# A two-layer graph network on one core: splitting in place, a deeper ring of loads, and a rewritten closing stage

### Which function is being tuned?

```
h1  = relu(adj @ (x  @ W1) + b1)
h2  = relu(adj @ (h1 @ W2) + b2)
out = layernorm(x + h2)          # over the 128 features, eps 1e-5
```

### What does the change do?

The kernel is rewritten:

- `a_lo` is written over the raw chunk, in one ring of 9 slots; `a_hi` keeps 4. A load waits for the matmuls of the chunk nine before (`a_used`) and no longer for `a_lo`.
- One chunk of the four in each closing row (block column 14, first half) is not split: it enters TensorE as raw float32 against an unrounded copy `z_raw`, two float32 matmuls of 512 columns in the place of six.
- `side`, which holds `x`, gets the layer-2 parts and the second bias added to it. In the closing stage ScalarE copies it into PSUM (`seed`) and the matmuls go on adding there; VectorE then takes the maximum with `x` (`x_again`, loaded during the last row), which is relu(sum + b2) + x. GpSimd is not used, and the pass of ScalarE for bias and relu is gone.
- Statistics are two `bn_stats` of 256 interleaved elements a row in the place of four of 128 and four `bn_aggr`.
- The lags of the closing stage are shorter (`normalise` runs 3 rows behind), and all loops are unrolled.

```diff
-RING = 4
+RAW = 9
+HI = 4
...
+        base_of_raw = base_of_y + 4 * size
+        a_lo = sb("a_lo", [P, RAW, HALF, BLOCK], F32R)
+        a_raw = nc.alloc_sbuf_tensor_at("a_raw", [P, RAW, HALF, BLOCK], F32, offset=base_of_raw)
+        a_hi = sb("a_hi", [P, HI, HALF, BLOCK], F32R)
...
+            def load(n):
+                c = chunks[n]
+                if n >= RAW:
+                    sp.wait_ge(a_used, n - RAW + 1)
+                if c.place is not None and plan.reread_before(n) is not None:
+                    sp.wait_ge(a_lo_made, split[plan.reread_before(n)] + 1)
+                sp.dma_start(raw(n), a_t[c.row * in_dram + CHUNKS * c.kb + c.half, :, :, :])\
+                    .then_inc(a_in[n % RAW], 16)
...
+            def round_chunk(n):
+                c = chunks[n]
+                if n in plan.loads:
+                    act.wait_ge(a_in[n % RAW], 16 * plan.loads[n])
+                if split[n] >= HI:
+                    act.wait_ge(a_used, plan.split_chunks[split[n] - HI] + 1)
+                nc.scalar.copy(hi(n), raw(n)).then_inc(a_hi_made, 1)
...
+            def seed(w):
+                act.wait_ge(two_left, before_closing + 1)
+                if w >= 2:
+                    act.wait_ge(residual_made, w - 1)
+                nc.scalar.copy(again[:, w % 2, :], side[:, w, :]).then_inc(seeded, 1)
...
+            def rest_of_chunk(n):
+                dve.wait_ge(a_hi_made, split[n] + 1)
+                nc.vector.tensor_tensor(lo(n), raw(n), hi(n), ALU.subtract).then_inc(a_lo_made, 1)
...
+            def add_x(w):
+                dve.wait_ge(a_used, closing(w + 1))
+                dve.wait_ge(x_again_in[w], 16)
+                nc.vector.tensor_tensor(side[:, w, :], again[:, w % 2, :], x_again[:, w, :], ALU.max)\
+                    .then_inc(residual_made, 1)
...
+            for w in rows:                       # VectorE, closing
+                for i in range(1, GROUP * CHUNKS):
...
+                    if i == 1 and w >= 2:
+                        measure(w - 2)
+                    if i == 2 and w >= 2:
+                        invert(w - 2)
+                    if i == 2 and w >= 1:
+                        add_x(w - 1)
+                    rest_of_chunk(closing(w) + i)
...
+                        if c.native:
+                            last = nc.tensor.matmul(total(s), z_raw[:, t * P:(t + 1) * P],
+                                                    y_place[:, c.place[2] + t, :] if c.place else
+                                                    a_raw[:, n % RAW, t, :],
+                                                    start=begins, stop=ends, skip_group_check=goes_on)
+                            continue
...
+            for w in rows:                       # TensorE, closing
+                pe.wait_ge(seeded, w + 1)
...
+                for i in range(GROUP * CHUNKS):
+                    if w == 0 and i == GROUP:
+                        pe.wait_ge(z_lo_made, blocks)
+                    sum_chunk(closing(w) + i)
...
+                    if i == 0 and w >= 1:
+                        turn(w - 1)
+            turn(last_row)
```

More of the change, by code:

```diff
@@ L32 @@
+from collections import namedtuple
 from contextlib import ExitStack
@@ L47 @@
 CHUNKS = TILES // HALF
-RING = 4
+RAW = 9
+HI = 4
 GROUP = 2
-LAGS = 8
 ALIGN = 32
@@ L94, in columns_kept, with __init__ @@
     return sum(GROUP * (phase + 1) <= kept_column(0, c, blocks) for c in range(GROUP))
[L97 to L102, removed]
+class Plan:
+    def __init__(self, blocks):
+        self.blocks = blocks
+        self.chunks, self.row_begins = [], []
+        for r in range(blocks):
+            phase, j = r // GROUP, r % GROUP
+            self.row_begins.append(len(self.chunks))
+            for kind, q, kb in row_plan(phase, blocks):
+                of = GROUP * q + j if kind == AGAIN else r
+                sums = {LAYER1: [("one", r)], FUSED: [("one", r), ("two", r)],
+                        AGAIN: [("again", phase, of)]}[kind]
+                for half in range(CHUNKS):
+                    place = None
+                    if kind == LAYER1 and kb // GROUP == phase and kb % GROUP < columns_kept(phase, blocks):
+                        place = ("z", half, kept_column(j, kb % GROUP, blocks))
+                    if kind == AGAIN and q == phase - 1 and kb % GROUP < columns_kept(q, blocks):
+                        place = ("z again", half, kept_column(j, kb % GROUP, blocks))
+                    self.chunks.append(Chunk(kind, of, kb, half, sums, place, False))
+        self.closing = len(self.chunks)
+        self.row_begins.append(self.closing)
+        for r in range(blocks):
+            for kb in range(blocks - GROUP, blocks):
+                for half in range(CHUNKS):
+                    native = kb == blocks - GROUP and half == 0
+                    place = ("y", 0, r) if native and r % HALF == 0 else None
+                    self.chunks.append(Chunk(CLOSE, r, kb, half, [("close", r)], place, native))
@@ L103, in __init__ @@
         self.first, self.last = {}, {}
-        for n, (kind, q, _, _) in enumerate(self.chunks):
-            sums = {LAYER1: ["one"], FUSED: ["one", "two"], AGAIN: [q]}[kind]
-            for s in sums:
+        for n, c in enumerate(self.chunks):
+            for s in c.sums:
                 self.first.setdefault(s, n)
                 self.last[s] = n
-        self.leaving = sorted((s for s in self.last if s != "one"), key=lambda s: self.last[s])
-        assert all(self.last[s] + RING < len(self.chunks) for s in self.leaving)
@@ L112, in __init__ @@
[L112 to L143, removed]
+        self.leaving = sorted((s for s in self.last if s[0] in ("two", "again")), key=lambda s: self.last[s])
+        self.left = {s: i + 1 for i, s in enumerate(self.leaving)}
+        agains = [s for s in self.leaving if s[0] == "again"]
+        self.bank = {s: i % 2 for i, s in enumerate(agains)}
+        self.freed_by = {s: agains[i - 2] for i, s in enumerate(agains) if i >= 2}
@@ new lines, in __init__ @@
+        twos = [s for s in self.leaving if s[0] == "two"]
+        self.freed_by.update({s: twos[i - 1] for i, s in enumerate(twos) if i >= 1})
+        seen = set()
+        self.first_of_row = set()
+        for s in self.leaving:
+            if s[-1] not in seen:
+                self.first_of_row.add(s)
+            seen.add(s[-1])
+        self.split, self.loads = [], {}
+        at_slot = [0] * RAW
+        for n, c in enumerate(self.chunks):
+            self.split.append(sum(not d.native for d in self.chunks[:n]))
+            if c.place is None or c.place[0] == "z":
+                at_slot[n % RAW] += 1
+                self.loads[n] = at_slot[n % RAW]
@@ L146, in gnn_kernel, with reread_before @@
+        self.split_chunks = [n for n, c in enumerate(self.chunks) if not c.native]
+        self.last_of_column = {c.kb: n for n, c in enumerate(self.chunks) if ("one", blocks - 1) in c.sums}
+    def reread_before(self, n):
+        return max((m for m in range(n) if self.chunks[m].place
+                    and self.chunks[m].place[0] == "z again"
+                    and self.chunks[m].place[1:] == self.chunks[n].place[1:]), default=None)
 def gnn_kernel(nc, a_t, x_t, w1, b1, w2, b2, ident, out):
@@ L147, in gnn_kernel @@
     blocks = x_t.shape[1] // BLOCK
-    phases = blocks // GROUP
-    rows = [Row(p, blocks) for p in range(phases)]
-    per_row = [len(r.chunks) for r in rows]
+    plan = Plan(blocks)
+    chunks, split = plan.chunks, plan.split
     in_dram = blocks * CHUNKS
-    begins = [GROUP * sum(per_row[:p]) for p in range(phases + 1)]
-    leaves = [GROUP * sum(len(r.leaving) for r in rows[:p]) for p in range(phases + 1)]
-    loads_begin = [[GROUP * sum(r.loads[s] for r in rows[:p]) for s in range(RING)] for p in range(phases + 1)]
@@ L157, in gnn_kernel @@
-    early = range(2 * GROUP, blocks - GROUP, 2)
-    closing = [(kb, half) for kb in range(blocks - GROUP, blocks) for half in range(CHUNKS)]
-    assert len(closing) == RING and blocks % 2 == 0 and GROUP == HALF == 2 and BLOCK == HALF * CHUNKS * P
+    rows = range(blocks)
+    last_row = blocks - 1
+    before_closing = len(plan.leaving)
+    assert GROUP == HALF == CHUNKS == 2 and blocks % 2 == 0
     with ExitStack() as ctx:
@@ L215, in gnn_kernel @@
         w1_in, weights_in, eps_set = sem("w1_in"), sem("weights_in"), sem("eps_set")
[L216 to L223, removed]
+        x_in = [sem(f"x_in{g}") for g in rows]
+        a_in = [sem(f"a_in{s}") for s in range(RAW)]
@@ L232, in gnn_kernel @@
[L232 to L235, removed]
-        stored = [sem(f"stored{s}") for s in range(2)]
[L238 to L313, removed]
+        two_left, seeded, residual_made = sem("two_left"), sem("seeded"), sem("residual_made")
+        x_again_in = [sem(f"x_again_in{r}") for r in rows]
@@ new lines, in gnn_kernel, with slot, raw @@
+        turned, measured, rooted = sem("turned"), sem("measured"), sem("rooted")
```

(220 more changed lines are left out.)

351 lines of the change are left out of this document (64 added, 287 removed).

### What did one profiled run look like?

The page is one execution under the profiler, slowest core; times in us unless marked ns, Lnnn a source line. Parts: engine busy times, 40 slices in busy tenths (PEclk is TensorE's granted clock), DMA queues, the critical chain, the costliest instruction groups (busy, mean ns, idle before and its releaser), DMA issues.

```text
span 1527.8 us, 20447 instructions
## 1 busy us (share of the span) xinstructions
PE 1461.7 (96%) x6464; PEld 1186.2 (78%) x6464; DVE 1091.3 (71%) x1144; ACT 889.5 (58%) x929; POOL 24.4 (2%) x20
## 2 busy tenths in 40 slices
PE   8988999999999999999999999999999999999875
PEld 6766777877788878888888888888888888887664
DVE  5867677777777767676766667667666567667998
ACT  5656566565556556555555555555555455446776
POOL 0000000000000000000000000000000000000122
PEclk9999999999999999999999999999999999999998
DMA  9987878787878787878878878768868778898874
GB/s 315 321 289 258 287 266 293 250 285 261 271 255 285 251 284 234 282 242 277 286 244 279 274 248 283 262 233 276 265 233 268 251 249 278 292 327 303 289 242 145
DMA packets 116560, 410.00 MB, mean 268 GB/s; under 512 B 13200, under 2 KB 13584, under 8 KB 116496
## 3 DMA queue, kind: packets, MB, share of 16 engines
q1 hardware_dynamic: 116496, 409.19, 79.5%
HBM read 404.95 MB, written 4.19 MB: 268 GB/s over the span
## 4 chain that ended last, share of the span: by engine, by line
PE 62%; DMA 18%; DVE 9%; ACT 7%; issue 2%; SPq 1%; ACTq 0%; DVEq 0%
DMA a_raw<-a_t 16%; PE one L651 8%; PE one L654 8%; PE one L653 8%; DVE a_lo L502 7%; PE again L651 6%; PE again L654 6%; PE again L653 6%; PE two L654 6%; PE two L653 6%; PE two L651 6%; ACT a_hi L409 6%; DMA z_place<-a_t 2%; ACT result L429 1%; PE small L671 1%
## 5 line engine op out<-in xcount | busy, mean ns | idle before, releaser
L502 DVE TENSOR_TENSOR a_lo<-a_raw,a_hi 128x1024 fp32r<-128x1024 f32 x692 | 847.4, 1226 | 382.7 <-ACT a_hi L409 363.0
L409 ACT CAST a_hi<-a_raw 128x1024 fp32r<-128x1024 f32 x692 | 728.1, 1052 | 554.0 <-DMA a_raw<-a_t 277.8
L651 PE MATMUL one<-a_hi,y_lo 128*128 128x512 f32 x1024 | 408.1, 399 | 21.4 <-DVE a_lo L502 19.6
L653 PE MATMUL one<-a_hi,y_hi 128*128 128x512 f32 x1024 | 399.7, 390 | 0.0
L654 PE MATMUL one<-a_lo,y_hi 128*128 128x512 f32 x1024 | 399.6, 390 | 0.0
L651 PEld LDWEIGHTS one<-a_hi,y_lo 128*128 128x128 f32 x1024 | 192.4, 188 | 83.0 <-DVE a_lo L502 38.3
L651 PE MATMUL again<-a_hi,z_lo 128*128 128x512 f32 x576 | 228.8, 397 | 22.9 <-DVE a_lo L502 21.2
L653 PE MATMUL again<-a_hi,z_hi 128*128 128x512 f32 x576 | 225.9, 392 | 0.0
L654 PE MATMUL again<-a_lo,z_hi 128*128 128x512 f32 x576 | 225.7, 392 | 0.0
L654 PEld LDWEIGHTS one<-a_lo,y_hi 128*128 128x128 f32 x1024 | 192.5, 188 | 41.0
L653 PEld LDWEIGHTS one<-a_hi,y_hi 128*128 128x128 f32 x1024 | 192.7, 188 | 36.8
(11 more groups left out here) (39 smaller groups left out, 377.1 us busy)
## 6 DMA issues: line engine op xcount, KB each, us to landing
a_raw<-a_t SPq DMA_DIRECT2D x692, 512.0 KB, 4.5
z_place<-a_t SPq DMA_DIRECT2D x40, 512.0 KB, 4.8
y_place<-a_t SPq DMA_DIRECT2D x24, 512.0 KB, 5.1
side<-x_t SPq DMA_DIRECT2D x16, 256.0 KB, 5.9
x_again<-x_t SPq DMA_DIRECT2D x16, 256.0 KB, 5.3
out<-result SPq DMA_DIRECT2D x16, 256.0 KB, 4.8
w_sb<-w SPq DMA_DIRECT2D x2, 64.0 KB, 2.9
id_sb<-ident SPq DMA_DIRECT2D x1, 64.0 KB, 3.9
```

The lines of the kernel that those rows point to most:

```text
L409: nc.scalar.copy(a_hi[:, n % RING, :, :], place).then_inc(a_hi_made, 1)
L502: nc.vector.tensor_tensor(a_lo[:, n % RING, :, :], place, a_hi[:, n % RING, :, :], ALU.subtract).then_inc(a_lo_made, 1)
L651: nc.tensor.matmul(total, lo[:, kb, k:k + P], a_hi[:, slot, t, :], start=begins_here and t == 0, stop=False)
L653: nc.tensor.matmul(total, hi[:, kb, k:k + P], a_hi[:, slot, t, :], start=False, stop=False)
```

### What were the times without the change?

| | |
|---|---|
| median of 3 runs | 1532.72 us |
| the profiled execution | its span is 1527.8 us; separate runs took 1531.98 to 1532.88 us |
| busy, share of span | PE 1461.7 us (96%), DVE 1091.3 (71%), ACT 889.5 (58%), POOL 24.4 (2%) |
| DMA | 410.00 MB, 268 GB/s mean, `a_t` chunks 512 KB each, 692 into `a_raw`, 40 into `z_place`, 24 into `y_place` |
| ScalarE `a_hi` from `a_raw`, x692 | 1052 ns each; 554.0 us idle before it, 277.8 of that until a load landed |
| VectorE `a_lo` from `a_raw`, x692 | 1226 ns each |
| chunk matmuls of 512 columns (6144 in all) | about 390 ns each in the records, one starting 0.228 us after the other when nothing waits |
| float32 matmuls of `sum_z` (L671), 128 columns | eight records start between 1392.3 and 1393.1 us, for four products |
| ScalarE `result` (L429), 128x128, four a row | 452 ns each |
| last store's data | last VectorE row `shift` at 1523.59 us |

### What did the forecast say?

Transfers and their latency were taken to bound the early stretch, TensorE the middle, VectorE the closing stage. Early rows 14, closing rows 8, tail 3 and loops 1 sum to 26 us: 1532.7 - 26 = 1507 us, between 1488 and 1525.

### Faster or slower?

The edit saved 4.4% of the run time.

| | before | after |
|---|---|---|
| median, range | 1532.80 us, 1531.98 to 1533.35 | 1465.12 us, 1463.83 to 1467.71 |
| ratio (95% interval) | 1 | 0.9562 (0.9548 to 0.9575) |
| span of the profiled execution | 1527.8 us | 1463.3 us |
| forecast | | 1507 us (1488 to 1525) |

The account below looks back on a forecast made before the run.

Parts of the forecast that it names:

- the term for the early rows: Early stretch: nine slots in place of four keep more transfers in flight; 14 us come back.
- two thirds of TensorE's slack: First 400 us: TensorE's slack is 45 us, of which bandwidth keeps two thirds; 14 us come back.
- the middle is left alone: Middle: TensorE is full, 1764 matmuls in 400 us, one each 0.227 us; the change leaves that alone.
- The closing row of 6.97 us: Closing stage before: a row takes 6.97 us, from (1505.76 - 1443.04) / 9; at 6.5 us after, 16 x 0.47 = 8 us back.
- the forecast 6.5: Closing stage after the change: a row is taken as 6.5 us, which gives 8 us back over 16 rows.
- TensorE becomes the limit at 6.35 us a row: Closing row: TensorE needs 6.35 us, VectorE and ScalarE about 6 us each, so TensorE becomes the limit.
- the relief of VectorE: Closing row: VectorE loses one split of 1.27 us, the aggregates and a delay; it should need about 6 us.
- GpSimd slows VectorE: Closing stage before: a 4-column VectorE operation takes 778 ns beside 150 ns neighbours while GpSimd runs; that delay goes.
- The strongest way to the other side: Closing rows take 8 us, early stretch gives nothing: 16 us more, 4 back, 1545 us; slower by over 0.2%: chance 0.09.
- lock step at 8 us a row: Closing rows: the maximum with x waits for a row's last matmul, ahead of the next splits in VectorE's queue; 8 us.
- Tail and loops: Behind the last chunk, 13.7 us before, shorter lags give 3 us back; the unrolled loops give 1 us.

### Why was the prediction wrong?

It had the direction and missed the size: 1507 us against 1465.1, outside 1488 to 1525. The step that failed is the term for the early rows, where the loads lag: 14 us were expected back, as two thirds of TensorE's slack there were put down to bandwidth, and the part ahead of the closing stage gave 45.7 us. The main cause of the gain is the number of slots that loads can fill ahead, nine in place of four, which hides the latency of the loads. With four raw slots put back in the new kernel, freed by the subtraction, and the stores kept at their distance, it takes 1533.2 us, ratio to before 1.0013 (1.0002 to 1.0025): the rest of the rewrite brings nothing measurable on four slots.

**Early rows: that the loads lag there was right, that bandwidth keeps two thirds of TensorE's slack was wrong.** The slack of the first 400 us was taken as 45 us. The sign that was misread was the DMA busy share of 0.88 from 66 to 130 us, at 293 GB/s. After the change the same stretch moves 330 GB/s at 0.89, and the 40 us from 20 us on reach 390 GB/s at 1.01, where the kernel before had 347 at 0.95. So the share doesn't tell how much more could be moved. The Trainium skill, "HBM Reference", Specifications (TRN2), puts a core that streams alone at about 425 GB/s; the 390 GB/s here does not reach it, but bears out that 293 was far from the limit. What held the rows is the time for which a slot is taken. With four slots the transfer (median 4.5 us), the rounding (1.05), the subtraction (1.23) and the hand-overs (taken as 0.3) make an estimated 7.1 us, or 1.77 us a chunk, where TensorE takes 1.37; row 1, which has 32 chunks, took 57.8 / 32 = 1.81 us a chunk with four slots put back. The estimate is a low one: for five raw slots it gives 1.42 and the row took 49.8 / 32 = 1.56, for six slots written in place 1.49 and the row took 51.0 / 32 = 1.59. With five raw slots, and four for the low parts, the part ahead of the closing stage was 3.6 us from that of the kernel after. ScalarE's waits of the first 400 us (total, times, longest), before and then after:

```profile
ACT a_hi L409 <- DMA a_raw<-a_t: 110.2, 149, 2.3
```
```profile
ACT a_hi L285 <- PE one L500: 47.5, 146, 0.7
```

Before, 149 waits of at most 2.3 us for a load, a little of each load; after, the wait is for TensorE.

**That the middle is left alone held.** Rows 8 to 13 take 592.7 us before and 593.0 us after.

**The closing row of 6.97 us was a wrong count.** Two reciprocals, at 1443.04 and 1505.76 us, were taken as nine rows apart and are eight apart; the timeline of the kernel before has these between them:

```profile
1450.83 0.16 DVE L572 RECIPROCAL guess<-guess 128x4 f32<-128x4 f32 x1
...
1458.89 0.16 DVE L572 RECIPROCAL guess<-guess 128x4 f32<-128x4 f32 x1
...
1466.69 0.17 DVE L572 RECIPROCAL guess<-guess 128x4 f32<-128x4 f32 x1
...
1474.57 0.16 DVE L572 RECIPROCAL guess<-guess 128x4 f32<-128x4 f32 x1
...
1482.36 0.16 DVE L572 RECIPROCAL guess<-guess 128x4 f32<-128x4 f32 x1
...
1490.23 0.17 DVE L572 RECIPROCAL guess<-guess 128x4 f32<-128x4 f32 x1
...
1497.94 0.17 DVE L572 RECIPROCAL guess<-guess 128x4 f32<-128x4 f32 x1
```

so a row took 62.72 / 8 = 7.84 us. From 1365.24 to 1448.88 us the kernel after shows 12 rows, 6.97 us each, over the forecast 6.5. The saving a row is 0.87 us, and not 0.47. Two errors partly cancelled: with the right count and the forecast 6.5 us this term would have been 16 x 1.34 = 21 us, the sum 39 and the forecast about 1493 us, still 28 us too high. The early rows are the larger part of the miss, 45.7 - 14 = 31.7 of 42 us.

**That TensorE becomes the limit at 6.35 us a row was only half right.** From 1360 to 1440 us it is busy 75.36 of 80 us and VectorE falls to 64.22, but the rows come 6.97 us apart, 0.6 us more than TensorE's work was summed up to. In the closing stage ScalarE waits 21.5 us in all for stores, and TensorE's weight loads 14.6 us for the maximum with `x`. The float32 chunk, which the prediction counted as the relief of VectorE, matters little: with all four chunks split the kernel takes 1466.1 us.

**That GpSimd slows VectorE was right.** With a GpSimd addition put back in each row, on the variant with all four chunks split, the kernel is 12.0 us slower. VectorE was busy 75.50 of 80 us in that variant, against 64.22 in the kernel after, where the cost may be smaller. Before the change the loss showed as 778 ns for a 4-column operation (163 ns after it), in the experiment as 1483 ns for a subtraction of 1217: it landed on the operation that met GpSimd's. The Trainium skill, "SBUF — State Buffer", SBUF: two separate sides, has VectorE and GpSimd share one port pair under an exclusive lock, which a VectorE operation with two SBUF inputs needs against a GpSimd operation that reads SBUF. The trace agrees: subtraction and small operation both have two such inputs, and a pair of subtractions takes 3.45 us in place of 2.35 across the GpSimd operation.

**The strongest way to the other side did not happen.** No lock step at 8 us a row: rows came 6.97 us apart. But the prediction had nothing of a neighbour of it: a store behind loads in one queue. With four or five raw slots and the stores left in place, ScalarE waited 79.3 and 57.2 us for them, and the kernels took 1573.8 and 1514.2 us.

**Tail and loops.** Behind TensorE's last chunk there were 13.7 us and are now 1463.3 - 1455.4 = 7.9 us; 5.8 us back against the forecast 3:

```profile
1454.97 0.39 PE L500 MATMUL again<-a_lo,z_hi 128*128 128x512 f32 x1
```

The unrolled loops were given 1 us. With the old rings in the new kernel the part ahead of the closing stage ends 0.8 and, with the stores kept at their distance, 2.2 us before that of the old kernel (1390.6 and 1389.2 against 1391.4), and all of the rest of the rewrite there is within that.

By stages, 45.7 + 18.8 = 64.5 us of the two spans are accounted for. What makes up the 18.8 us of the closing stage is not shown: GpSimd's work put back costs 12 us on the busier variant, and the old rings alone 24.6 us (142.2 against 117.6), which don't add up. TensorE's granted clock may take a part in it: it averaged 0.91 from 1391.4 to 1430 us before, 1.00 in the kernel after up to 1450 us, and 0.88 from 1430 us on with four slots put back. By these means it can have cost an estimated 3.5 us at most in the stretch before, and 12 us at most with four slots. How the rest of the rewrite would do on four slots at the full clock was not measured.

### What carries over to other kernels?

A DMA busy share just under 0.9 doesn't show that bandwidth is spent: it stood at 0.88 and 0.89 with 293 and 330 GB/s. Divide the time for which a slot is taken, from issue of the load to the operation that frees it, by the number of slots. If that is over what the consuming engine needs for a chunk, try more slots first, and leave a margin: measured rows were 0.04 to 0.14 us a chunk over this estimate. Slots shared by input and output (in place) are held longer (six of them took 1539.4 us, five raw and four low ones 1514.2), so count them by their own holding time, and when the ring's length changes, look at what else stands in the same transfer queue. Where an edit leaves TensorE gaps, read the granted clock of that stretch before the whole loss is put down to the edit. Before a row's time is taken from two marks, count the marks between them.

### What did the runs show of the hardware?

- From 20 to 60 us the core moved 390 GB/s with nine slots of 512 KB, and 347 GB/s with four in the kernel before; the median from issue to landing was 7.0 us there against 5.6. With five raw slots it was 376 GB/s and 5.6 us.
- A float32 matmul of 512 columns shows as two records that start 0.43 us apart (their weight loads start at 1441.91 and 1442.34 us), so it costs 0.86 us against 3 x 0.228 = 0.68 us for the three rounded products. In exchange one rounding of 1.05 us and one subtraction of 1.22 us fall away.
- With GpSimd adding 128x512 elements beside it, VectorE's subtractions lost 16 us in all over 16 rows, and the kernel 12 us.
- At a granted clock of 1.00 (the level of 2.4 GHz) TensorE's weight loads of a chunk start 0.23 us apart, and at the lower level (1.2 GHz) 0.43 us apart, as from 1449.79 to 1452.35 us with four slots put back and the stores kept at their distance. In the closing stage of that run TensorE showed as busy 78.72 of 101 us, at a mean clock of 0.88; with five raw slots it was busy 107.33 of 151 us, and the clock stayed at 1.00.
